# A cross-attention block on eight cores: the last score chunk in query halves, value chunks split during the scores, quarter transfers, and a shorter row norm

### What is the reference?

```python
# B=2, 512 queries, 8192 context rows, D=512
x = x + xattn(layernorm(x), ctx, ctx)        # the stage that the change acts on
x = x + attn(layernorm(x))                   # 16 heads, causal, decay weights
x = x + ffn(layernorm(x))                    # soft mixture of 8 experts, 256 slots each

def xattn(Q, K, V):
    scores = einsum('bqd,bkd->bqk', Q, K) / sqrt(D)
    scores = where(mask, NEG, scores)
    return einsum('bqk,bkd->bqd', softmax(scores, axis=2), V) @ W.T + b

def rmsnorm(x, gamma):                       # applied to layernorm(x) at the head of ffn
    n = norm(x, axis=-1)
    return x / maximum(n, 1e-12) * sqrt(D) * gamma
```

### What was edited?

- The first context chunk is laid out by tiles in memory and arrives in four transfers, two of them ahead of the last two tiles of x; its high and low parts are taken in another order around the norm of x.
- Both of the first two value chunks have buffers of their own and are split during the scores (after score chunks 7 and 14).
- The last score chunk is computed for the left 256 queries first (four tiles), then for the right 256. Maximum, spread, shift, exponential and split run by halves, in 12 pieces over the first two probability chunks; value chunk 0 is multiplied for the left queries, then for the right. The low part of the third value chunk is made in two halves.
- GpSimd's row sums wait for the third low part (p_lo) instead of the second.
- The row norm's factor takes two operations on VectorE instead of five.

```diff
-AHEAD = N_VAL + 1
-AHEAD_BUFFER, AHEAD_LOAD, AHEAD_SPLIT = WBUFS, 4, 8
+AHEAD = [N_VAL, N_VAL + 1]
+AHEAD_LOAD = {4: N_VAL, 11: N_VAL + 1}
+AHEAD_SPLIT = {7: N_VAL, 14: N_VAL + 1}
...
+        LEFT, RIGHT = slice(0, NQ // 2), slice(NQ // 2, NQ)
+        PIECES = ([(k, LEFT) for k in range(CT)] + [(k, RIGHT) for k in range(CT)]
+                  + [(CT + k, slice(0, NQ)) for k in range(CT)])
...
@@ SyncE
+            load_x(1)
+            sp.dma_start(cst[:, C_ID:C_ONE], consts[0][:, C_ID:C_ONE]).then_inc(const_loaded, 16)
+            load_first(0)
+            load_first(1)
+            load_x(2)
+            load_x(3)
+            load_first(2)
+            load_first(3)
...
@@ GpSimd
-            pool.wait_ge(p_lo, 2)
+            pool.wait_ge(p_lo, 3)
             for tile in range(KT):
                 if tile % CT == 0:
                     pool.wait_ge(exp_done, tile // CT + 1)
...
@@ ScalarE
             square_root(halves[0])
+            first_high(0)
+            first_high(1)
             turn_hi("x", 0, qT[0])
             turn_hi("x", 1, qT[0])
+            first_high(2)
+            first_high(3)
...
+            for i, (tile, cols) in enumerate(PIECES):
+                if i == CT:
+                    hi_part(N_VAL + 2)
+                act.wait_ge(*piece_mark(i, tile_shifted, shifted))
+                nc.scalar.activation(S[:, tile, cols], S[:, tile, cols], ACT.Exp, bias=exp_up[:, 0:1],
+                                     scale=DOWN / D ** 0.5).then_inc(piece_mark(i, tile_exp, exp_done)[0], 1)
+                act.wait_ge(*piece_mark(i, tile_exp, exp_done))
+                nc.scalar.activation(pp[tile // CT][0][:, tile % CT, cols], S[:, tile, cols], ACT.Copy).then_inc(
+                    piece_mark(i, tile_hi, p_hi)[0], 1)
...
@@ VectorE
+            for k in range(CT):
+                keep_half(0, k)
+                half_maximum(0, k)
+            keep_half(1, 0)
+            half_reduce(0)
+            half_maximum(1, 0)
             piece_shift(0)
             piece_shift(1)
+            keep_half(1, 1)
+            piece_low(0)
+            half_maximum(1, 1)
             piece_shift(2)
-            piece_low(0)
+            keep_half(1, 2)
             piece_low(1)
             piece_shift(3)
+            half_maximum(1, 2)
+            keep_half(1, 3)
+            half_maximum(1, 3)
             piece_low(2)
+            piece_low(3)
+            half_reduce(1)
+            lo_part(N_VAL + 2, 0)
+            piece_shift(4)
+            for i in range(5, len(PIECES) - 1):
+                piece_shift(i)
+                piece_low(i - 1)
+            piece_shift(len(PIECES) - 1)
...
-            piece_shift(4)
-            piece_low(3)
-            shift(1)
-            piece_low(4)
-            p_low(1)
+            shift(2)
+            piece_low(len(PIECES) - 2)
+            piece_low(len(PIECES) - 1)
...
-                link(nc.vector.reciprocal(rstd[:, cols], root[:, 0, cols]))
-                link(nc.vector.scalar_tensor_tensor(norm[:, cols], root[:, 1, cols], D ** 0.5, rstd[:, cols],
-                                                    ALU.mult, ALU.mult))
-                link(nc.vector.tensor_scalar(norm[:, cols], norm[:, cols], 1e-12, None, ALU.max))
-                link(nc.vector.reciprocal(norm[:, cols], norm[:, cols]))
-                link(nc.vector.scalar_tensor_tensor(factor[:, cols], norm[:, cols], D ** 0.5, rstd[:, cols],
-                                                    ALU.mult, ALU.mult))
+                link(nc.vector.scalar_tensor_tensor(norm[:, cols], root[:, 0, cols], 1e-12 / D ** 0.5, root[:, 1, cols],
+                                                    ALU.mult, ALU.max))
+                link(nc.vector.reciprocal(factor[:, cols], norm[:, cols]))
...
@@ TensorE
+            for k in range(CT):
+                left_tile(k)
+            right_tile(0)
+            turn_half(0)
+            right_tile(1)
             pe.wait_ge(stat_dve, 1)
-            spread(2, rcol).then_inc(stat_mm, 1)
-            keep_busy(3, 9, *values)
-
-
-            for j in range(KC):
+            spread(LEFT_BANK, rcol, range(2)).then_inc(stat_mm, 1)
+            right_tile(2)
+            right_tile(3)
+            pe.wait_ge(ahead_lo, len(AHEAD))
+            for k in range(CT):
+                pe.wait_ge(*piece_mark(k, tile_lo, p_lo))
+                attend(0, k, range(2), k == 0)
+                if k == 1:
+                    turn_half(1)
+                if k == 2:
+                    pe.wait_ge(stat_dve, 2)
+                    spread(2, rcol).then_inc(stat_mm, 1)
+            values = w[chunk_buffer(AHEAD[1])][0][:, 0, 0:P], w[chunk_buffer(AHEAD[1])][0][:, 1, :]
+            keep_busy(3, 2, *values)
+            for k in range(CT):
+                pe.wait_ge(*piece_mark(CT + k, tile_lo, p_lo))
+                attend(0, k, range(2, QT), k == 0).then_inc(products, 1)
+            keep_busy(3, 2, *values)
+            for k in range(CT):
+                pe.wait_ge(*piece_mark(2 * CT + k, tile_lo, p_lo))
+                attend(1, k, range(QT)).then_inc(products, 1)
```

More of the change, by code:

```diff
@@ L102, in chunk_use @@
 def chunk_use(n):
-    return sum(chunk_buffer(m) == chunk_buffer(n) for m in range(n + 1))
+    return sum(chunk_buffer(m) == chunk_buffer(n) for m in range(1, n + 1))
 def products_after(n):
@@ L203, in program @@
         qT = [view(A, 2 * i, 2, F16, DC, NQ) for i in range(2)]
-        pp = [[view(A, at + 2 * i, 2, F16, CT, 512) for i in range(2)] for at in (4, 0)]
+        pp_ring = [[view(A, at + 2 * i, 2, F16, CT, 512) for i in range(2)] for at in (8, 0)]
         x_nat = view(A, 12, 4, F32, QT, 512)
@@ L249, in program @@
         out_own = view(S, 46, 1, F32, 512)
-        raw = [raw_2[:, u, :] for u in range(2)] + [view(A, 4 * u, 4, F32, CT * 512) for u in (0, 1, 3)]
+        raw = [raw_2[:, u, :] for u in range(2)] + [view(A, 4 * u, 4, F32, CT * 512) for u in (0, 1, 3, 3)]
         w = [[x_[:, u, :, :] for x_ in (whi_2, wlo_2)] for u in range(2)]
-        w += [[view(A, 8 + 4 * u + 2 * i, 2, F16, CT, 512) for i in range(2)] for u in (0, 1, 0)]
+        w += [[view(A, at + 2 * i, 2, F16, CT, 512) for i in range(2)] for at in (8, 12, 8, 4)]
+        pp = [w[0] if j == 0 else pp_ring[j % 2] for j in range(KC)]
         warm = w[1][0][:, 0, :]
-        raw_loaded = [sem(f"raw_loaded{u}") for u in range(WBUFS + 1)]
+        raw_loaded = [sem(f"raw_loaded{u}") for u in range(WBUFS + len(AHEAD))]
         ahead_hi = sem("ahead_hi")
@@ L262, in program @@
         wq_scaled = sem("wq_scaled")
+        first_loaded = [sem(f"first_loaded{k}") for k in range(CT)]
         first_hi = sem("first_hi")
@@ L383, in program, with half_bank, piece_mark @@
         HEAD_PIECES = [slice(0, QT * P), slice(QT * P, NB)]
-        raw_0 = raw[0].rearrange("p (c n) -> p c n", c=DC)
+        MAX_BANK, LEFT_BANK = (6, 0), 7
+        def half_bank(h, k):
+            return k if h else CT + k
+        raw_0 = raw[0].rearrange("p (k c n) -> p k c n", k=CT, c=DC)
         def first_tile(chunk, k):
             return chunk[:, :, k * P:(k + 1) * P]
-        PIECES = [(0, slice(0, NQ // 2)), (0, slice(NQ // 2, NQ))] + [(k, slice(0, NQ)) for k in range(1, CT)]
-        LAST_PIECE = len(PIECES) - 1
+        LEFT, RIGHT = slice(0, NQ // 2), slice(NQ // 2, NQ)
+        PIECES = ([(k, LEFT) for k in range(CT)] + [(k, RIGHT) for k in range(CT)]
+                  + [(CT + k, slice(0, NQ)) for k in range(CT)])
+        LAST_PIECES = [2 * CT - 1, 3 * CT - 1]
+        def piece_mark(i, of_piece, of_chunk):
+            if i in LAST_PIECES:
+                return of_chunk, LAST_PIECES.index(i) + 1
+            return of_piece, i + 1 - sum(last < i for last in LAST_PIECES)
         def hidden_tile(i, k):
@@ L565, in hi_part @@
                 if before is not None:
-                    act.wait_ge(products, products_after(before))
+                    act.wait_ge(products, products_after(N_VAL if n == N_VAL + 3 else before))
                 if n == N_WQ:
@@ L585, in turn_hi, with first_high @@
                                      ACT.Copy, scale=UP).then_inc(turned_hi, 1)
+            def first_high(k):
+                act.wait_ge(first_loaded[k], 16)
+                nc.scalar.activation(first_tile(w[0][0], k), raw_0[:, k, :, :], ACT.Copy, scale=UP).then_inc(
+                    first_hi if k < CT - 1 else split_hi, 1)
             square_root(halves[0])
+            first_high(0)
+            first_high(1)
             turn_hi("x", 0, qT[0])
             turn_hi("x", 1, qT[0])
[L592 to L595, removed]
+            first_high(2)
+            first_high(3)
             square_root(halves[1])
@@ L599, in _ @@
             act.wait_ge(setup_done, 1)
-            for n in range(1, N_VAL + 1):
+            for n in range(1, N_VAL):
                 hi_part(n)
-                if n == AHEAD_SPLIT:
-                    hi_part(AHEAD)
+                if n in AHEAD_SPLIT:
```

(116 more changed lines are left out.)

67 lines of the change are left out of this document (34 added, 33 removed).

### What does the profiler show before the change?

How to read it: one execution, slowest core, us unless ns; L and a number is a source line. 1 busy time by engine, 2 the same in 40 slices (tenths; PEclk the granted TensorE clock), 3 DMA queues, 4 the chain that set the end, 5 groups by cost and what they waited for, 6 DMA issues and landing times.

```text
span 804.6 us, 12823 instructions; the slowest of 8 cores (802.0 to 804.6 us)
## 1 busy us (share of the span) xinstructions
PE 781.0 (97%) x5316; PEld 486.4 (60%) x5316; DVE 607.1 (75%) x686; ACT 449.9 (56%) x617; POOL 223.3 (28%) x117
## 2 busy tenths in 40 slices
PE   7999999999999999999988989999999999999997
PEld 4644444444444444457456656555688888888885
DVE  4877787776887998978599888666786866685662
ACT  3211211125465888634589746554786776686763
POOL 0000000000999999941057602310800000000000
PEclk9999999999999999999999999999999999999999
DMA  6623233220375535432840001001636367447710
GB/s 182 226 104 105 105 104 104 98 95 19 107 234 172 182 124 202 157 137 104 185 131 2 2 1 53 1 1 53 209 105 190 115 220 260 141 146 240 218 46 14
DMA packets 18201, 98.51 MB, mean 122 GB/s; under 512 B 2400, under 2 KB 2912, under 8 KB 7776
## 3 DMA queue, kind: packets, MB, share of 16 engines
q1 hardware_dynamic: 18144, 97.69, 36.6%
HBM read 93.23 MB, written 0.26 MB: 116 GB/s over the span
## 4 chain that ended last, share of the span: by engine, by line
PE 86%; DVE 6%; ACT 4%; issue 2%; DMA 1%; SPq 1%; DVEq 0%; ACTq 0%
PE psum L1394 27%; PE psum L1396 27%; PE psum L1395 27%; ACT A L705 2%; DMA raw<-in_ctx_stream 1%; SPq L486 1%; PE psum L1598 1%; DVE A L1117 1%; PE psum L1795 1%; PE psum L1673 1%; PE psum L1409 1%; PE psum L1424 1%; DVE S L918 0%; PE psum L1799 0%; DVE A L1197 0%
## 5 line engine op out<-in xcount | busy, mean ns | idle before, releaser
L569 ACT ACTIVATE whi<-raw 128x2048 f16<-128x2048 f32 x51 | 97.2, 1906 | 185.6 <-PE psum L1396 156.7
L525 POOL TENSOR_TENSOR run_sum<-run_sum,S 128x512 f32<-128x512 f32 x64 | 142.5, 2227 | 204.7 <-DVE A L1017 198.8
L888 DVE SCALAR_TENSOR_TENSOR wlo<-raw,whi 128x2048 f16<-128x2048 f32 x50 | 120.6, 2412 | 43.8 <-ACT whi L569 43.7
L1394 PE MATMUL psum<-whi,A 128*128 128x512 f16 x272 | 103.1, 379 | 0.8 <-DVE A L918 0.7
L1394 PE MATMUL psum<-A,whi 128*128 128x512 f16 (+1 forms) x272 | 100.5, 370 | 3.5 <-DVE wlo L927 3.5
L1396 PE MATMUL psum<-whi,A 128*128 128x512 f16 x272 | 103.1, 379 | 0.0
L1395 PE MATMUL psum<-wlo,A 128*128 128x512 f16 x272 | 103.1, 379 | 0.0
L1395 PE MATMUL psum<-A,whi 128*128 128x512 f16 (+1 forms) x272 | 100.5, 369 | 0.0
L1396 PE MATMUL psum<-A,wlo 128*128 128x512 f16 (+1 forms) x272 | 100.4, 369 | 0.0
L1394 PE MATMUL psum<-S,whi 128*128 128x256 f16 (+1 forms) x304 | 84.6, 278 | 0.3 <-DVE S L918 0.3
L1395 PE MATMUL psum<-S,whi 128*128 128x256 f16 (+1 forms) x304 | 84.6, 278 | 0.0
(11 more groups left out here) (198 smaller groups left out, 1535.4 us busy)
## 6 DMA issues: line engine op xcount, KB each, us to landing
raw<-in_ctx_stream SPq DMA_DIRECT2D x31, 1024.0 KB, 5.1
raw<-in_first_stream SPq DMA_DIRECT2D x16, 1024.0 KB, 11.5
A<-in_first_stream SPq DMA_DIRECT2D x16, 1024.0 KB, 15.9
S<-in_second_stream SPq DMA_DIRECT2D x8, 1024.0 KB, 6.9
raw<-in_square_stream SPq DMA_DIRECT2D x5, 1024.0 KB, 5.0
S<-in_slot_embeds SPq DMA_DIRECT2D x4, 1024.0 KB, 9.0
S<-in_slot_turned SPq DMA_DIRECT2D x4, 1024.0 KB, 8.4
S<-A SPq DMA_DIRECT2D x32, 128.0 KB, 2.3
```

Of the source, the lines that this page charges most:

```text
L525: nc.gpsimd.tensor_tensor(run_sum[:, :], run_sum[:, :], S[:, tile, :], ALU.add).then_inc(sum_kept, 1)
L569: nc.scalar.activation(flat(w[u][0]), raw[u], ACT.Copy, scale=1.0 if n == N_WQ else UP).then_inc(ahead_hi if n == AHEAD else split_hi, 1)
L888: nc.vector.scalar_tensor_tensor(flat(w[u][1]), raw[u], UP, flat(w[u][0]), ALU.mult, ALU.subtract).then_inc(ahead_lo if n == AHEAD else sp ...
L1394: nc.tensor.matmul(out_, lhs[0], rhs[0], start=start, stop=False)
```

### How fast was the old version?

| what | value |
|---|---|
| median of 3 runs | 807.87 us (807.43 to 808.23) |
| the profiled execution | 806.77 us, span of its slowest core 804.6 us |
| spans of the cores | 802.0 to 804.6 us |
| granted clock of the cores | 0.997 to 1.0 |
| busy share PE, DVE, ACT, POOL | 97%, 75%, 56%, 28% |
| share of the chain that ended last: PE, DVE, ACT | 86%, 6%, 4% |

### Did it help?

About level: a run takes 0.49% more time than it did.

| | before | after |
|---|---|---|
| median | 808.23 us (8 runs) | 811.59 us (8 runs, 810.25 to 814.78) |
| ratio of the compared runs | | 1.0049 (1.0032 to 1.0067) |
| spans of the cores in the profiled execution | 802.0 to 804.6 us | 805.9 to 809.7 us |
| mean granted clock of the cores there | 0.997 to 1.0 | 0.991 to 0.996 |
| profiled execution | 806.77 us | 811.5 us |

The change costs 0.5%: 4.0 us by the ratio, 3.4 us by the medians. Runs in which part of the chip was held at a lower clock for long (of the kernel before, those of 897 and 942 us) are left out of the ratio.

What follows compares the result with a forecast made beforehand. The prediction took TensorE to bound the stage, with GpSimd's row sums taking back the gain. Its terms, +0.5 - 1.1 + 1.0 = about +0.4 us, gave 807.87 to 808.2, called 808.0 us, range 804.3 to 810.6.

Steps and rivals of the forecast that it cites:

- the matmul that takes the row sums: At the end of the stage, TensorE's sum matmul was to fall at 351.2 us, 0.5 us later than before.
- the row norm: On VectorE's chain, twice: five small operations of 0.98 us become two of about 0.4 us; 1.1 us won in all.
- the clock: Behind the 6 us wait at the sums, half a chance of a lower clock costing up to 2 us; entered as +1.0.
- what happens to the gain: TensorE, 5.7 us ahead, waits about 6 us from 345 us for GpSimd's row sums, which takes the whole gain back.
- the start: The first product, at 14.11 us before, starts 1.2 us earlier with two quarter transfers ahead of x's last two tiles.
- when GpSimd begins: GpSimd's row sums start after the third low part, at 203 us, 2.5 us later, and end at about 351.
- The strongest other side: GpSimd's additions run faster or start earlier, so 3 to 4 of 5.7 us survive: 803.5 us (over 0.2% faster: 0.26).

### Why was the prediction wrong?

The prediction was "about the same", 808.0 us with a range up to 810.6; it came out at 811.59, slower by 0.5%. Its sum had three terms: the matmul that takes the row sums 0.5 us later, the row norm 1.1 us shorter, and 1.0 us for the clock. The step that failed is the clock: the lower clock behind the wait at the sums cost 3.4 us and is the main cause of the loss.

- **Right in its path, small in size: what happens to the gain.** It was forecast that GpSimd's row sums, 64 additions without a break, become the end of the stage: that their later start (the third low part for the second) makes TensorE stand about 6 us at its sum matmul, at 351.2 us. (By its own figures, 203 us and 148.44 us of additions, it would be 351.4, and its total 0.2 us higher.) Measured on the profiled core: a wait of 5.41 us and a sum matmul at 351.93 us, against 350.72 on the core profiled before. The stage ahead of it became 4.3 us shorter (4.5 forecast), and none of it reached the end. The sum matmul came 1.2 us later instead of 0.5, and 2.0 us later in the mean of the eight cores (348.7 to 350.7). With the additions gated on the first low part, and nothing else altered, the wait was gone and the kernel ran at 0.9970 of the time before (0.9955 to 0.9985).

- **Wrong, and the main cause of the loss: the clock behind the wait.** It was taken as a half chance of up to 2 us, and entered as +1.0. Measured: all eight cores of the profiled execution lost clock behind the wait (from the sum matmul to the next turn they took 5.6 to 6.8 us for 3.4 before). On the profiled one the sum matmuls took 1.87 us for 0.95, the next twelve products came every 0.42 us instead of every 0.216, and the next turn came 3.4 us later behind the sum matmul than before (6.81 us for 3.40). With 24 filler matmuls ahead of the wait, and the sums just as late, the clock stayed at 1.00 and the ratio to the kernel before was 1.0007 (0.9998 to 1.0017) in place of 1.0049: 3.4 us. Both halves of the term were too small. The size: the stretch at the lower clock was 7 us long, and half of that is 3.5 us; a stretch of 10 us, as the forecast had it, would have cost 5 us by the same working, and not up to 2. The chance: it rested on the reading that the clock had survived an idle stretch of 3.46 us at the start of the kernel before. It had not; the first product behind that stretch still took 0.27 us, the eighth 0.42, and the granted clock was at the lower level by 16 us (start us, us; then stretches of TensorE with busy time and count, granted clock, DMA share, GB/s, on the core profiled before):

```profile
14.76 0.37 PE L1394 MATMUL psum<-A,whi 128*128 128x256 f16 x1
14.92 0.42 PE L1395 MATMUL psum<-A,whi 128*128 128x256 f16 x1
...
14.00:16.00 2.00, 1.89 (x13) 0.70 0.58 217
16.00:18.00 2.00, 2.00 (x11) 0.50 0.01 2
18.00:20.00 2.00, 2.00 (x19) 0.95 0.04 8
```

Of the eight cores before, this was the one that had idled longest there, and the only one that lost clock. Over all the profiled executions such a stretch at the start went either way: a core kept 1.00 behind 3.56 us of idling, and another lost it behind 2.74 us. The Trainium skill says of this clock, in "TensorE: Matmul & The Clock Gate", section "What's actually happening", that the throttled state is the default and activity releases it; the stretch at 0.51 from 352 to 359 us, and 1.00 behind it, agrees.

- **Wrong: the start.** The first product was to come 1.2 us earlier. On the profiled core it came at 14.29 us, against 14.11 before. It needs the low part of x, which VectorE makes only after the statistics of x's third tile and the low part of the second quarter of the context chunk, and both of their transfers can land late: on that core ScalarE waited for the second quarter until 11.11 us and VectorE for the third tile of x until 11.75. With the 24 fillers ahead of the wait, where the clock behind it cannot blur the comparison, the eight cores had their first product at 11.59 to 14.57 us (mean 12.78), and with the start put back as well at 13.10 to 14.17 (mean 13.45); the time of the two was the same within the noise (ratios of 1.0007 and 0.9998). The last core was no earlier, and the time is that of the last core. Five of the eight cores also had a granted clock of 0.83 or less between 12 and 22 us after the change, one before. In the profiled executions of the six kernels with small edits it was none, none and one with the new start, and none, one and three with the old, so this is no fixed part of the change.

- **Off by 2.4 us: when GpSimd begins.** Forecast at 203 us, measured 205.43 on the slowest core and 202.20 to 207.12 over all. On that core 1.3 us of the miss is the start's gain that was not there, and 1.1 us is VectorE, which reached the third low part later within the stage. The additions took 146.44 us there for 148.44 on the core profiled before (145.9 to 146.5 over the cores for 146.0 to 148.5), which by luck gave most of that back.

- **Right as far as it goes: the row norm.** 0.98 us became 0.39 us in each half, 1.2 us in all (1.1 forecast). But between the turn behind the sums and the row norm something else was lost that the prediction did not count: TensorE waits there for VectorE, and VectorE for transfers, 1.4 to 2.0 us over the cores where it was 0.4 to 0.7, and the stretch became 0.9 us longer in the mean. With the fillers and a full clock it was as long. Its cause is open.

- **The account.** In the mean of the eight cores of the two profiled executions the sum matmul came 2.0 us later, the stretch from there to the next turn took 3.1 us more, that loss added 0.9 us, and the row norm gave 1.2 us back: 4.9 us in all (spans of 803.1 and 808.0 us). Of the 2.0 us about 1 us is clock that more cores lost in the first 22 us, by an estimate from the granted clock there (0.83 over 10 us is 1.7 us for a core). Over all compared runs the time, which is that of the slowest core, rose by 4.0 us.

- **The strongest other side** was that 3 to 4 us of the gain survive. With the additions gated on the first low part the kernel came out only 2.4 us under the time before (0.9970), and of the stage's 4.3 us 2.0 survived, as three VectorE operations at that point took 9.06 us beside GpSimd instead of 4.80.

### What carries over to other kernels?

Before shortening a stage, look for the slow side engine that runs through it without a break, and add its start and its length: here 1.8 us of slack stood against a gain of over 4 us, and the change moved that engine's start the wrong way as well. A wait of TensorE costs more than its length: 5.4 us of idling took another 3.4 us through the clock, so count the first microseconds of work behind a wait at half speed (7 us here), or put filler in front of it. Before a wait is called harmless to the clock, look at the granted clock in the stretch behind it, and not at the first matmul. A gain at the start of an eight-core kernel counts only if the last core has it.

### What did the runs show of the hardware that was not expected?

- Behind a wait that all cores had, pairs of cores can go on at a granted clock of 0.81 for over 150 us (362 to 520 us), which cost those cores about 13 us in one execution (820.1 and 820.3 us beside 805.9 to 807.7). Such pairs, with spans of 814 to 823 us, came in all five runs of the kernel with its start put back (a wait of 5.4 us), in six of 12 with the sums gated on the second low part and in six of 10 with both put back (2.8 us), but in none of the eight runs of the changed kernel itself (5.4 us on most cores), and in none of the 32 runs with filler ahead of the wait or with no wait. What decides it is open. The Trainium skill, in "TensorE: Matmul & The Clock Gate", section "Seeing it yourself", describes a third state of 13/16 of the clock that holds a whole die under dense matmuls of several cores. The level agrees (0.81); here two of the eight cores had it, not a die, and in the kernel before all eight cores kept a mean of 0.997 to 1.0 with TensorE 97% busy.
- Three VectorE operations that read two SBUF operands took 4.80 us alone and 9.06 us beside GpSimd's additions, while the 64 additions took 146.4 us from 205 us on, 148.9 from 198 on. An operation that reads one operand from PSUM took 2.28 us either way.
- The same 256 KB transfer of a quarter chunk was ready for ScalarE at 6.63 us on one core and at 9.77 us on another, in one execution.
